# One-hot targets made on VectorE instead of ScalarE, and all scatter tables cleared at the start, in a graph network kernel

### Which function is being tuned?

```python
h = jnp.maximum(_layernorm(x, axis=-1), 0.0)
# layer 0, message per edge and sum per node
x_j = node_features[col]
m = jnp.einsum('ei,ej,ijh->eh', x_j, edge_attr_e3nn, W_msg_tp) * norm_msg_tp
m = jax.nn.silu(m)
m = m @ W_msg_lin * norm_lin
agg = jax.ops.segment_sum(m, row, num_segments=n_nodes)
...
# layer 1
msg = jnp.einsum('ea,aoi,ei->eo', edge_attr, weight_matrix, x_j)
aggr = jax.ops.segment_sum(msg, dst, num_segments=num_nodes)
...
# layer 2: encoder, two rounds of edge MLP, node MLP, decoder
ce = jnp.concatenate([e, n[senders], n[receivers]], axis=-1)
e = e + _ln(_mlp(ce, edge_blk_w0[s], ...), edge_blk_g[s], edge_blk_beta[s])
agg = jax.ops.segment_sum(e.astype(jnp.float32), receivers, num_segments=num_nodes)
...
# layer 3: two graph convolutions with normalised edge weights
msg = xw[r] * norm[:, None]
out = jax.ops.segment_sum(msg, c, num_segments=num_nodes)
```

### What was edited?

Three edits.

1. The setup clears all six tables of each of the five names, not only those in use.
2. `general()` clears tables only in the message pass (three tables of `agg0`), as the others are already clear; its tile `nothing` exists once.
3. ACT's squares, copies and Relu for the targets are gone, and so are the tiles `away` and `ready_`. DVE makes the targets at the end of `sum_`, in four comparisons of the offsets with iota, straight to fp8. SP waits for DVE's last step of the block instead of ACT's before it stores them.

```diff
@@ setup, ACT
-            for tables, in_use, width in ((agg0, 3, F), (agg1, 1, F + 1), (agg2, 2, D), (agg3, 1, F), (agg4, 1, F)):
-                for table in tables[0:in_use]:
+            for tables, width in ((agg0, F), (agg1, F + 1), (agg2, D), (agg3, F), (agg4, F)):
+                for table in tables:
                     act.dma_start(table.rearrange("(p r) f -> p (r f)", p=P),
                                   zero[:, 0:ROWS // P * width]).then_inc(zeroed, 16)
@@ sorting pass, SP
-                        sp.wait_ge(bs.sem, bs.at(f"target{len(HOTS) - 1}", k - 2))
+                        sp.wait_ge(bs.sem, bs.at("attrs", k - 2))
...
-                    sp.wait_ge(bs.sem, bs.at(f"target{len(HOTS) - 1}", k))
+                    sp.wait_ge(bv.sem, bv.end(k))
                     sp.sem_inc(sp_tick, 1)
                     sp.dma_start(hots_d[b].squeeze(0), targets_[x][:, :]).then_inc(lists_out[x], 16)
@@ sorting pass, DVE, end of sum_
                     dve.tensor_copy(lists[x][:, LIST_SRC:LIST_SRC + 1].bitcast(I32), s[:, SPILL, 27:28]).then_inc(bv.sem, 1)
+                    for g, (c, e) in enumerate(HOTS):
+                        dve.tensor_tensor(targets_[x][:, :].bitcast(FP8).rearrange("p (c l) -> p c l", l=LANES)[:, c:e, :], bc3(s[:, c:e, 1], [LANES, e - c, LANES]),
+                                          iota128[:, :].unsqueeze(1).broadcast_to([LANES, e - c, LANES]), ALU.is_equal,
+                                          saturate=False).then_inc(bv.sem, 1)
@@ sorting pass, ACT, sum_
-                    for g, (c, e) in enumerate(HOTS):
-                        if g:
-                            act.wait_ge(bs.sem, bs.at(f"target{g - 1}", k))
-                        elif before:
-                            act.wait_ge(bs.sem, bs.end(k - 1))
-                        for n in range(c, e):
-                            last = act.activation(away[:, n - c, :], iota128[:, :], ACT.Square, scale=-1.0, bias=slots[x][:, n, 1:2])
-                        last.then_inc(bs.sem, 1)
-                        act.wait_ge(bs.sem, bs.at(f"away{g}", k))
-                        act.activation(ready_[:, :], lane[:, 0:1], ACT.Copy).then_inc(bs.sem, 1)
-                        act.activation(targets_[x][:, c * LANES // 2:e * LANES // 2].bitcast(FP8), away[:, 0:e - c, :].rearrange("p c l -> p (c l)"), ACT.Relu,
-                                       scale=-1.0, bias=1.0, saturate=False).then_inc(bs.sem, 1)
@@ edge_pass, general(): SP, and the like on POOL and DVE
-                    if rnd == 0:
-                        sp.wait_ge(again, again0 + 1)
-                        for t in to_clear:
+                    if kind == "message":
+                        sp.wait_ge(again, 1)
+                        for t in range(3):
```

More of the change, by code:

```diff
@@ L584, in sorted_message @@
                                                  "middle", "low"]
-                       + [f"hot{g}" for g in range(len(HOTS))] + ["same", "repeats", "repeated", "to_spare", "if_repeated", "spill_at", "spill_from"])
+                       + [f"hot{g}" for g in range(len(HOTS))] + ["same", "repeats", "repeated", "to_spare", "if_repeated", "spill_at", "spill_from"]
+                       + [f"target{g}" for g in range(len(HOTS))])
             bt = Chain(sem(f"{name}_sum_t"), 0, ["rows"] + [f"added{g}" for g in range(len(HOTS))] + ["merged"])
-            bs = Chain(sem(f"{name}_sum_s"), 0, ["weights", "gaps", "attrs", "rows_out"]
-                       + [f"{w}{g}" for g in range(len(HOTS)) for w in ("away", "ready", "target")] + ["merged_out"])
+            bs = Chain(sem(f"{name}_sum_s"), 0, ["weights", "gaps", "attrs", "rows_out", "merged_out"])
             added, sooner_made = sem(f"{name}_added"), sem(f"{name}_sooner_made")
@@ L606, in sorted_message @@
             targets_ = tiles("targets", [LANES, SLOTS // 2], BF16)
-            away, ready_ = tile("away", [LANES, 9, LANES]), tile("ready", [LANES, 1])
             across = tile("across", [P, BLOCK_T])
@@ L2306, in flat2 @@
         return ap.rearrange("p a b -> p (a b)")
-    again_so_far = [0]
     def edge_pass(name, tables, target, width, agg, kind, rnd=0):
@@ L2412, in edge_pass @@
                             for engine in ("sync", "gpsimd", "vector", "scalar", "tensor")}
+                again = sem("tables_again")
+                nothing = sb("nothing", [P, ROWS // P * F], F32, st)
             else:
@@ L2501, in general @@
                 def general():
-                    if rnd == 0:
-                        pool.wait_ge(again, again0 + 1 + 16 * len(to_clear))
+                    if kind == "message":
+                        pool.wait_ge(again, 49)
                     gathers(0, 0, True)
```

### What did one profiled run look like?

How to read it: one execution, slowest core, us unless ns; L and a number is a source line. 1 busy time by engine, 2 the same in 40 slices (tenths; PEclk the granted TensorE clock), 3 DMA queues, 4 the chain that set the end, 5 groups by cost and what they waited for, 6 DMA issues and landing times. The chain is left out here.

```text
span 23916.3 us, 724917 instructions
## 1 busy us (share of the span) xinstructions
PE 19082.8 (80%) x285234; PEld 16921.9 (71%) x285234; DVE 13013.3 (54%) x32631; ACT 7798.8 (33%) x16816; POOL 5176.0 (22%) x3991
## 2 busy tenths in 40 slices
PE   2666666667589985999999999869999999678797
PEld 1666666666388884777777777747777777578787
DVE  3777777777344444444444444444444444455555
ACT  1444444444122222444444444422222222211111
POOL 1888888888000000000000000000000000001010
PEclk9555555555577776999999999979999999755555
DMA  1222222222122221333333333224444444234344
GB/s 51 53 52 53 54 54 54 52 51 52 48 84 85 86 77 59 99 101 100 100 101 100 100 100 100 92 81 130 130 130 130 130 130 130 78 119 148 115 148 124
DMA packets 1482546, 2202.11 MB, mean 92 GB/s; under 512 B 773750, under 2 KB 960900, under 8 KB 1438480
## 3 DMA queue, kind: packets, MB, share of 16 engines
q1 hardware_dynamic: 1168296, 1839.20, 24.6%
q10 hardware_dynamic: 173744, 272.32, 3.2%
q0 software_dynamic: 139040, 67.50, 3.0%
HBM read 1651.47 MB, written 523.16 MB: 91 GB/s over the span
## 5 line engine op out<-in xcount | busy, mean ns | idle before, releaser
L752 POOL DMA_INDIRECT records<-e_sort_rec,e_sort_index x3300 | 4338.5, 1315 | 1063.7 <-issue 1046.9
L2203 PE MATMUL e_s_ps_g<-e_s_parts,e_s_pick 128*128 128x64 bf16 x65340 | 3019.1, 202 | 640.5 <-DVE e_s_to_hot L1887 293.8
L2203 PEld LDWEIGHTS e_s_ps_g<-e_s_parts,e_s_pick 128*128 128x128 bf16 x65340 | 2750.8, 104 | 913.6 <-issue 359.0
L2296 POOL DMA_INDIRECT e_s_spill<-send,e_s_lists x220 | 212.1, 964 | 11441.8 <-DVE e_s_g_sb L1907 5906.8
L1327 PE MATMUL e_s_g<-e_s_parts,e_s_pick 128*128 128x16 bf16 x65340 | 1817.4, 174 | 362.3 <-DVE e_s_values L1243 224.1
L2208 PE MATMUL e_s_ps_g<-e_s_window,e_s_to_hot 128*128 128x64 bf16 x23100 | 2012.9, 201 | 116.8 <-issue 116.6
L1327 PEld LDWEIGHTS e_s_g<-e_s_parts,e_s_pick 128*128 128x128 bf16 x65340 | 1778.9, 104 | 409.9 <-DVE e_s_values L1243 245.0
L1903 DVE COPY e_s_g_sb<-e_s_ps_g 128x512 f32<-128x512 f32 x880 | 607.4, 690 | 2601.4 <-PE e_s_ps_h L2226 1245.2
L2250 PE MATMUL e_s_ps_sum<-e_s_unit,e_s_wide 128*128 128x128 f32 (+1 forms) x15400 | 1914.8, 276 | 5.3 <-DVE e_s_merged L1967 5.2
L1084 PE MATMUL e_sort_acc<-e_sort_thirds,e_sort_hot 128*128 128x48 f32 x7260 | 1574.7, 414 | 364.1 <-DVE e_sort_hot L914 364.1
L1084 PEld LDWEIGHTS e_sort_acc<-e_sort_thirds,e_sort_hot 128*128 128x128 f32 x7260 | 1557.0, 332 | 396.5 <-DVE e_sort_hot L914 396.5
(11 more groups left out here) (483 smaller groups left out, 34963.7 us busy)
## 6 DMA issues: line engine op xcount, KB each, us to landing
e_s_rows<-rows_d SPq DMA_DIRECT2D x330, 1088.0 KB, 5.2
e_s_hot<-hots_d SPq DMA_DIRECT2D x550, 560.0 KB, 3.6
e_s_states<-states SPq DMA_DIRECT2D x880, 256.0 KB, 3.6
e_s_to_rows<-rows_d SPq DMA_DIRECT2D x220, 608.0 KB, 6.0
e_s_rows<-rows_d SPq DMA_DIRECT2D x220, 544.0 KB, 4.8
e_s_rows<-rows_d SPq DMA_DIRECT2D x220, 512.0 KB, 3.9
e_s_to_rows<-rows_d SPq DMA_DIRECT2D x220, 512.0 KB, 4.8
states<-e_s_first_t ACTq DMA_DIRECT2D x440, 256.0 KB, 2.1
```

Source lines behind the costliest of these rows:

```text
L752: pool.indirect_dma_start(records, bass.IndirectOffsetOnAxis(ap=index[x][:, t:t + 1], axis=0), rec[x][:, t, :], None,).then_inc(written[x] ...
L2203: pe.matmul(to_, pick[p][:, h, here], parts[:, SPAN * c + h, r, :], start=h == 0 and r == 0, stop=False)
```

### How long did it take before?

| | |
|---|---|
| median of three runs | 23902.73 us |
| the profiled execution | 23918.15 us, span 23916.3 us |
| PE busy | 19082.8 us (80%) |
| DVE busy | 13013.3 us (54%) |
| ACT busy | 7798.8 us (33%) |
| POOL busy | 5176.0 us (22%) |
| POOL L752, scatter of records | x3300, 4338.5 us, mean 1315 ns |
| ACT L1001, squares for the targets | x3850, 1170.8 us, mean 388 ns |
| setup, until the first node pass loads its input | 242.17 us |
| sorting pass, first to last scatter | 477.9 to 6029.1 us |

### What was expected?

The prediction took POOL's row of scatters to bound the sorting pass and the clearing to lie on the setup's path; 204 us (setup) plus 174 us (POOL) gave +378 us, 24280 us against the median, range 24095 to 24350.

### Faster or slower?

The kernel now needs 1.6% more time.

The changed kernel takes 24280.42 us (median of four timed runs, 24269.72 to 24339.84) against 23905.4 us: 1.0162 times the time before, 95% interval 1.0144 to 1.0179, or 375 us more. The profiled execution took 24120.88 us, with a span of 24119.1 us. Its setup and its sorting pass are used here.

What follows compares the result with a forecast made beforehand.

Steps and rivals of the forecast that it cites:

- POOL as the period: Sorting pass: POOL's row of scatters, waiting only for issue, sets the period of 50.6 us a block over 110 blocks.
- The hold-up by two SBUF inputs: Sorting pass: DVE's four new two-SBUF-input comparisons delay POOL by 1.6 us a block, +174 us (98 to 229).
- two scatters are longer: Sorting pass: under the new DVE group two scatters lengthen by 1.53 us together, taken as 1.6 us a block.
- 1319 to about 1370: Sorting pass: sign that the mean scatter (L752) rises from 1319 to about 1370 ns.
- its 0 us: Sorting pass: by the skill's rule that descriptor generation is spared, the POOL term would be 0; the prediction argued against it.
- The clearing: Setup: 28.0 MB more to clear, 215 us at 130 GB/s, less 11 us of SP's work done meanwhile: +204 us.
- DVE hides its 5.0 us: Sorting pass: DVE's new group of 5.0 us fits in its 8.7 us idle time a block, leaving 3.7 us.
- ACT's relief: Sorting pass: ACT loses 14.9 us a block, about 1.7 ms in all, none on the path, so it gives back nothing.
- The rest of the kernel keeps its 17.86 ms: After the sorting pass: the time from its end to the kernel's end stays at 17.86 ms.
- The rival "faster": Sorting pass: shifted DVE work removes POOL's collisions, up to 440 us back, 23667 us; chance 0.02.

Runs made afterwards that it cites:

- e2: The changed kernel with only the eight tables cleared, so the targets on DVE alone: 24080.48 us, 176.0 us slower than the kernel before.
- e5: Eight tables, targets on DVE, and the four target comparisons made once more into a tile nobody reads: 24256.74 us, 355.8 us slower than the kernel before.
- e7: The kernel before, ACT still making the used targets, DVE making them too into a spare tile: 24078.08 us, 177.1 us slower than before.
- e8: The changed kernel run once more, unaltered, for a second profile: 24292.3 us (median of two), span 24293.3 us.
- e3: The changed kernel with iota for the four target comparisons read from PSUM, sums of cells 30 to 32 partly left out: 24078.05 us.
- e3b: The changed kernel with iota of the target comparisons read from PSUM and sums of cells 30 to 32 added up by DVE each block: 24066.2 us.
- e1: The kernel before with all thirty tables cleared in the setup and nothing else: 24103.15 us, 198.7 us slower than before.
- e4: The kernel before with iota read from PSUM in three comparisons (L811, L816, L914), part of the sums left out: 23638.33 us, 266.1 us faster.
- e6: The changed kernel with ACT's clearing of the thirty tables held until all of SP's loads have landed: 24278.96 us.

### Why was the prediction right, and where it was off?

**POOL as the period: right.** Its waits are issue but for a few us in all, before and after. e2, e5 and e7 change DVE and ACT, and the time follows the length of POOL's instructions: POOL is busy 190, 364 and 182 us longer than before, and the runs are 176, 356 and 177 us longer.

**The hold-up by two SBUF inputs: right in mechanism and sum, off in its parts.** 174 us were forecast; 176.0 (e2), 177.1 (e7), 180 for a second group (e5), 178.9 in the profile and 199 in that of e8. e3 and e3b show that the second SBUF input is the cause. But the prediction's step "two scatters are longer" missed one instruction: the new group lies where POOL issues the spill addition. POOL is busy 180.8 us longer in all; scatters account for 4456.0 - 4338.5 = 117.5 of it (mean 1315 to 1350 ns, where I had said 1319 to about 1370 in the middle of the pass), and the additions for 241.9 - 180.7 = 61.2. In the block shown above the addition loses 1.08 us and one scatter 0.51, together the 1.6 that I had put on two scatters. That the sum came out has a part of luck: I had priced two scatters under L914, and never looked at which POOL instruction would stand there.

By the rule of the Trainium skill, "SBUF — State Buffer", section "Who interferes with whom", a tensor_tensor with two SBUF inputs is inferred to spare descriptor generation. Here 2.22 and 2.10 us under L913 against 1.19 us under the PSUM form in e3b say that it doesn't for these indirect transfers. The prediction got its 0 us from this inference. If a scatter counts as an instruction that reads SBUF (its index and its record lie there), the rule on readers that it quoted first already says that the two contend; no run here tells the two readings apart. The same section's other half, that an instruction with at most one SBUF input and outside the two-port modes does not contend, agrees with e3b.

**The clearing: right in kind, 8 us too dear.** 204 us were forecast, 195.7 measured in the profile (198.7 in e1's time). This lies below the prediction's own 198 to 215 for the term. Both numbers in it were a little off, the same way. SP is let go at 313.3 us instead of 101.2, so the added clearing takes 212.1 us and not 215: queue 10 ran at 132 GB/s, not 130. And in this time SP got 212.1 - 195.7 = 16.4 us of its work through, where I took 11: the 32 loads of w_msg, which took 16.54 us by themselves in the earlier trace rows. That lies within the 5 to 17 of the prediction, near its end.

**DVE hides its 5.0 us: right.** The group lasts 5.02 us; 5.6 us of idle time remain (4.8 in e8), where 5 were forecast. e5 shows how little more would fit.

**ACT's relief: right.** 1692 us less busy time (1.7 ms forecast), worth nothing by e7 against e2.

**"The rest of the kernel keeps its 17.86 ms": right for all kernels but one execution.** From the end of DVE's sorting work to the end e8 takes 24293.3 - 6454.2 = 17839 us, before 23916.3 - 6058.6 = 17858; the first profile of the changed kernel has 17686. The prediction had no term for an execution that is 160 us off in passes that didn't change.

**The rival "faster"** put 440 us on all collisions and had them paid back in full. Counted over the whole pass of the kernel before, scatters last 421 us longer than 1187 ns each would. e4 left 98 us of it, and of 360 us only 266 came: a period that is one engine's row shrinks only down to the next chain.

The median of 24280 us against a forecast of 24280 is closer than its terms deserve. The setup was 8 us too high, and the sorting pass differs by 20 us between two profiles of the same kernel (5817.7 and 5838.3 us on DVE). In e8 the scatters' stretch is 199 us longer than before, not 179, and the passes behind it are 19 us shorter: the two make up for each other.

### What carries over to other kernels?

When an engine's row of instructions has no waits but issue, look at the spread of their durations: the difference between median and mean can be a cost, and what lies beside the long ones on another engine is the first thing to test. Moving work to an engine with idle time is free only if its instructions don't hold up the one that sets the period; here an input in PSUM in place of SBUF made the same work free. Here a transfer of large packets on one queue held small loads on another, though nobody waited for the large one yet, and putting it behind the loads didn't help, as the first pass waits for both.

### What did the runs show of the hardware that was not expected?

- The kernel before loses 76 us of its setup to the sharing: DVE starts at 204 us with the eight clearings in front, at 128 us with none (e6).
- The hold-up acts on both kinds of indirect transfer that POOL issues here: on the scatters, and on the addition, whose median over the pass rises from 1627 to 2539 ns.
- With one of the two inputs in PSUM it is gone, and not only smaller: 362 scatters beside the group in e3b, none more than 0.03 us over 1187 ns.
- The same program can have one execution in which unchanged passes are 88 us (of 2457) and 30 us (of 1325) shorter at a granted clock of 0.74 against 0.73 and of 0.50 in both. It was one of twelve profiles, and the cause is open.
